# Attention a: separate bank rings for row maxima and exponentials, and another order of units

**Trace summary.** How to read it: one execution, slowest core, us unless ns; L and a number is a source line. 1 busy time by engine, 2 the same in 40 slices (tenths; PEclk the granted TensorE clock), 3 DMA queues, 4 the chain that set the end, 5 groups by cost and what they waited for, 6 DMA issues and landing times. The chain is left out here.

```text
span 822.5 us, 13056 instructions
## 1 busy us (share of the span) xinstructions
PE 715.3 (87%) x4932; PEld 491.8 (60%) x4932; DVE 485.0 (59%) x929; ACT 423.3 (51%) x814; POOL 135.7 (16%) x114
## 2 busy tenths in 40 slices
PE   4977888898876988997899999999999999768686
PEld 2763333333264877564576777776777778548475
DVE  6667666565076674435464646464656555675776
ACT  2542156556626864144364646464646565431685
POOL 4000010011303300000222222222222220231300
PEclk9986598899797995978899999999999999869899
DMA  7000000000009302001000000000010100000001
GB/s 239 1 1 1 2 1 1 2 3 1 2 1 233 121 0 68 14 1 26 14 14 15 14 14 15 14 14 18 10 24 4 26 1 2 1 1 1 0 1 52
DMA packets 11869, 19.96 MB, mean 24 GB/s; under 512 B 2432, under 2 KB 8832, under 8 KB 11488
## 3 DMA queue, kind: packets, MB, share of 16 engines
q1 hardware_dynamic: 11392, 18.28, 8.2%
q10 hardware_dynamic: 416, 0.85, 0.3%
HBM read 13.49 MB, written 1.05 MB: 18 GB/s over the span
## 5 line engine op out<-in xcount | busy, mean ns | idle before, releaser
L396 PE MATMUL banks<-k_hl,q_hl 128*128 128x512 f32 (+3 forms) x576 | 139.3, 369 | 7.1 <-DVE q_hl L1523 4.2
L445 DVE TENSOR_REDUCE nmax<-banks 128x1 f32<-128x256 f32 (+7 forms) x128 | 96.5, 754 | 83.0 <-PE banks L398 82.4
L471 ACT ACTIVATE prob_b<-banks,nmax 128x256 f32<-128x256 f32 (+7 forms) x128 | 94.8, 741 | 68.3 <-DVE nmax L445 67.0
L639 DVE TENSOR_REDUCE nmp<-banks 128x2 f32<-128x1024 f32 (+3 forms) x96 | 88.8, 955 | 51.0 <-PE banks L583 44.3
L396 PEld LDWEIGHTS banks<-k_hl,q_hl 128*128 128x128 f32 x576 | 95.1, 192 | 35.2 <-issue 17.0
L665 ACT ACTIVATE pT_a<-banks 128x1024 f32<-128x1024 f32 (+3 forms) x96 | 75.2, 811 | 59.8 <-PE banks L604 59.1
L463 ACT ACTIVATE pT_b<-banks 128x512 f32<-128x512 f32 (+2 forms) x96 | 52.0, 541 | 71.8 <-PE banks L407 71.5
L407 PE MATMUL banks<-ident,prob_b 128*128 128x128 f32 x576 | 86.1, 276 | 0.3 <-ACT pT_b L463 0.3
L1531 POOL TENSOR_TENSOR swp<-swp,sin 64x1024 f32<-64x1024 f32 x14 | 33.2, 2374 | 284.9 <-DMA swp<-xn 284.9
L420 PE MATMUL banks<-pT_b,c_tok 128*64 128x128 f32 x1152 | 77.3, 279 | 0.6 <-DVE oT_b L453 0.5
L420 PEld LDWEIGHTS banks<-pT_b,c_tok 128*64 128x64 f32 x1152 | 61.7, 137 | 11.3 <-issue 10.2
(11 more groups left out here) (255 smaller groups left out, 1223.5 us busy)
## 6 DMA issues: line engine op xcount, KB each, us to landing
swp<-xn SPq DMA_DIRECT2D x28, 128.0 KB, 2.3
w_ob<-in_L_attn_b_W_o SPq DMA_DIRECT2D x1, 2048.0 KB, 18.9
x<-in_L_attn_a_x SPq DMA_DIRECT2D x2, 512.0 KB, 5.9
w_fc<-in_L_ffn_w_fc SPq DMA_DIRECT2D x1, 1024.0 KB, 10.0
w_pr<-in_L_ffn_w_proj SPq DMA_DIRECT2D x1, 1024.0 KB, 12.4
w_qc<-in_L_attn_b_W_qc SPq DMA_DIRECT2D x1, 1024.0 KB, 8.6
w_idx<-in_L_attn_b_W_idx SPq DMA_DIRECT2D x1, 1024.0 KB, 5.0
out<-x SPq DMA_DIRECT2D x8, 128.0 KB, 1.8
```

The costliest lines, as they stand in the source:

```text
L396: ins = pe.matmul(out, q, kk[:, c0:c0 + n], start=(m == 0), stop=(m == len(ps) - 1 and not last))
L445: dve.tensor_reduce(k.nmax[:, qt_of[i], units[u][0] * hu + j:units[u][0] * hu + j + 1], scores_of(i), AX.X, ALU.max, negate=True).then_inc ...
L471: act.activation(probs_of(i, 0, nk), scores_of(i), ACT.Exp, bias=k.nmax[:, qt_of[i], h:h + 1], accum_out=k.den[:, qt_of[i], h:h + 1]).then ...
L639: dve.tensor_reduce(k.nmp[:, u % 2, ch, qt % 4, 2 * p:2 * p + 2], pair_of("max", i)[:, :, 0:n], AX.X, ALU.max, negate=True).then_inc(s("ma ...
```

**Timings so far.**

| | us |
|---|---|
| time, median of 3 runs (824.87 to 830.98) | 826.84 |
| the profiled execution's own time | 824.26 |
| its span | 822.5 |
| first reduction to the row maxima starts at | 62.42 |
| last copy of P V in this stage ends at | 227.20 |
| the last unit's maxima are copied from PSUM at | 214.69 |
| TensorE busy in the whole span | 715.3 |
| VectorE busy in the whole span | 485.0 |
| ScalarE busy in the whole span | 423.3 |

**Task.**

```python
q, k, v = split(x @ Wqkv)                       # 16 heads of 16 dims, S = 1024
scores = einsum('bhqd,bhkd->bhqk', q, k) * HD ** (-0.5)
scores = where(causal, scores, -1e9)
a = softmax(scores, axis=-1)
o = einsum('bhqk,bhkd->bhqd', a, v)
return o @ Wo
```

**Change tried.** Maxima get a ring of three single banks (0, 1, 2) and go one head at a time; exponentials and the turned maxima get a ring of two pairs (banks 3 to 6), two heads at a time; P V has bank 7 alone, and is multiplied in pieces of 256 queries, but for the first key tile of a unit. The four long units come first. `ordered()` is rewritten as a model that picks at each step what can begin first. The store of the maxima waits, in addition, until the unit before has begun its exponentials.

```diff
-    UNITS = [(0, 0), (1, 0), (1, 1), (1, 2), (1, 3), (0, 1), (0, 2), (0, 3)]
+    UNITS = [(1, 0), (1, 1), (1, 2), (1, 3), (0, 0), (0, 1), (0, 2), (0, 3)]
     SLOTS = 5
+    MAX_HEADS, MAX_BANKS = 1, (0, 1, 2)
+    EXP_HEADS, EXP_BANKS = 2, (3, 5)
...
-                    for p in range(2):
-                        self.maxes.append((u, qt, c, p, min(BANK, (qt + 1) * P - c * BANK)))
+                    for h in range(0, 4, self.MAX_HEADS):
+                        self.maxes.append((u, qt, c, h, min(BANK, (qt + 1) * P - c * BANK)))
...
+        self.values = []
+        for i, (_, kt, q0) in enumerate(self.tiles):
+            step = BANK // 2 if kt else BANK
+            self.values += [(i, a, min(a + step, BANK)) for a in range(q0, BANK, step)]
...
     def ordered(self):
-        out, m, e, t, n_tile = [], 0, 0, 0, 0
-        dve = act = 0.0
-        while m < len(self.maxes) or e < len(self.exps):
-            if t < len(self.UNITS) and m >= min(self.max_end[t] + 3, len(self.maxes)) and (t < 2 or n_tile >= self.tile_end[t - 2]):
-                out.append(("turn", t))
-                t += 1
-            u = self.exps[e][0] if e < len(self.exps) else None
-            ready = u is not None and u < t and m >= min(self.max_end[u] + 6, len(self.maxes))
...
+        out, m, e, t, v = [], 0, 0, 0, 0
+        pe = dve = act = 0.0
+        max_free, exp_free = [0.0] * len(self.MAX_BANKS), [0.0] * len(self.EXP_BANKS)
+        m_ready, m_in, exp_done, v_done, out_done = [], [], [], [], []
+        handoff = 0.2
+        while m < len(self.maxes) or e < len(self.exps) or v < len(self.values):
+            options = []
+            if m < len(self.maxes) and self.maxes[m][0] <= t + 1:
+                options.append((max(pe, max_free[m % len(max_free)]), 1, dve, "max"))
+            slot = (e + t) % len(exp_free)
+            if t < len(m_ready) and (t < 2 or v > self.value_end[self.tile_end[t - 2] - 1]):
+                options.append((max(pe, m_ready[t], exp_free[slot]), 0, 0.0, "turn"))
...
+            begin, _, _, kind = min((b + (0.0 if k != "value" or max(b, pe) + 0.4 < min(dve, act) else 0.3), p, f, k)
+                                    for b, p, f, k in options)
...
+            if kind == "max":
+                _, _, _, _, n = self.maxes[m]
+                pe = begin + 0.1 + n * self.MAX_HEADS / 4800
+                dve = max(dve, pe + handoff) + 0.17 + n * self.MAX_HEADS / 960
+                max_free[m % len(max_free)] = dve + handoff
...
-    def pair_of(kind, i):
-        at = 2 * (w.ring.index((kind, i)) % 3)
-        return k.ps[:, at:at + 2, :]
+    def max_banks(i):
+        at = w.MAX_BANKS[i % len(w.MAX_BANKS)]
+        return k.ps[:, at:at + w.MAX_HEADS, :]
+
+    def exp_banks(kind, i):
+        at = w.EXP_BANKS[w.exp_ring.index((kind, i)) % len(w.EXP_BANKS)]
+        return k.ps[:, at:at + w.EXP_HEADS, :]
 
     def turned(u):
-        return k.ps[0:8, 6 + u % 2, :]
+        return exp_banks("turn", u)[0:8, 0, :]
+
+    def summed():
+        return k.ps[:, 7, :]
...
-                free("max", i)
-                out = pair_of("max", i)
+                if i >= len(w.MAX_BANKS):
+                    pe.wait_ge(s("max"), i - len(w.MAX_BANKS) + 1)
+                out = max_banks(i)
...
-                if kt == 0 and u >= 2:
-                    pe.wait_ge(s("o_out"), u - 1)
...
+                    if kt == 0 and u >= 1:
+                        pe.wait_ge(s("o_out"), u)
                 for j in range(4):
-                    ins = pe.matmul(k.ps[32 * j:32 * j + 32, 6 + u % 2, q0:BANK], k.v_a[:, kt, 4 * g + j, :],
-                                    k.pT[:, i % w.SLOTS, j, 0:BANK - q0], start=(kt == 0), stop=last)
-                ins.then_inc(s("pv"), 1)
+                    ins = pe.matmul(summed()[32 * j:32 * j + 32, a:b], k.v_a[:, kt, 4 * g + j, :],
+                                    k.pT[:, i % w.SLOTS, j, a - q0:b - q0], start=(kt == 0), stop=(i + 1 == w.tile_end[u]))
+                if b == BANK:
+                    ins.then_inc(s("pv"), 1)
...
                 sp.wait_ge(s("m_row"), u + 1)
+                if u >= 1:
+                    sp.wait_ge(s("exp_scores"), w.exp_start[u - 1] + 1)
```

More of the change, by code:

```diff
@@ L513, in __init__ @@
                 self.tiles.append((u, kt, q0))
-                for p in range(2):
-                    self.exps.append((u, kt, p, q0))
+                for h in range(0, 4, self.EXP_HEADS):
+                    self.exps.append((u, kt, h, q0))
             self.tile_end.append(len(self.tiles))
+        self.values = []
+        for i, (_, kt, q0) in enumerate(self.tiles):
+            step = BANK // 2 if kt else BANK
+            self.values += [(i, a, min(a + step, BANK)) for a in range(q0, BANK, step)]
@@ L517, in __init__ @@
+        self.value_end = [n for n in range(len(self.values)) if self.values[n][2] == BANK]
+        self.per_tile = 4 // self.EXP_HEADS
         self.diagonal = [kt >= 4 * self.UNITS[u][0] for u, kt, _ in self.tiles]
         self.order = self.ordered()
-        self.ring = [x for x in self.order if x[0] in ("max", "exp")]
+        self.exp_ring = [x for x in self.order if x[0] in ("turn", "exp")]
     def ordered(self):
-        out, m, e, t, n_tile = [], 0, 0, 0, 0
-        dve = act = 0.0
-        while m < len(self.maxes) or e < len(self.exps):
-            if t < len(self.UNITS) and m >= min(self.max_end[t] + 3, len(self.maxes)) and (t < 2 or n_tile >= self.tile_end[t - 2]):
+        out, m, e, t, v = [], 0, 0, 0, 0
@@ new lines, in ordered @@
+        pe = dve = act = 0.0
[9 more added lines that the diff above has]
+                options.append((max(pe, m_ready[t], exp_free[slot]), 0, 0.0, "turn"))
+            if e < len(self.exps) and self.exps[e][0] < t:
+                u, tile = self.exps[e][0], e // self.per_tile
+                if tile < self.SLOTS or v > self.value_end[tile - self.SLOTS]:
+                    held = v_done[self.value_end[tile - self.SLOTS]] if tile >= self.SLOTS else 0.0
+                    options.append((max(pe, m_in[u], exp_free[slot], held - 0.5), 1, act, "exp"))
+            tile, a, b = self.values[min(v, len(self.values) - 1)]
+            if v < len(self.values) and (tile + 1) * self.per_tile <= e:
+                ready = exp_done[(tile + 1) * self.per_tile - 1] + (0.9 if self.diagonal[tile] else 0.0)
+                u, kt, q0 = self.tiles[tile]
+                if kt == 0 and a == q0 and u:
+                    ready = max(ready, out_done[u - 1])
+                options.append((max(pe, ready), 0, 0.0, "value"))
+            begin, _, _, kind = min((b + (0.0 if k != "value" or max(b, pe) + 0.4 < min(dve, act) else 0.3), p, f, k)
+                                    for b, p, f, k in options)
+            begin -= 0.3 * (kind == "value" and begin > pe)
+            begin = max(begin, pe)
+            if kind == "max":
[3 more added lines that the diff above has]
+                max_free[m % len(max_free)] = dve + handoff
+                out.append(("max", m))
+                m += 1
+                if m in self.max_end:
+                    dve += 0.6
+                    m_ready.append(dve + handoff)
+            elif kind == "turn":
+                pe = begin + 0.45
+                act = max(act, pe + handoff) + 0.6
+                exp_free[slot] = act + handoff
+                m_in.append(act + 3.0)
@@ L527, in ordered @@
                 out.append(("turn", t))
                 t += 1
-            u = self.exps[e][0] if e < len(self.exps) else None
-            ready = u is not None and u < t and m >= min(self.max_end[u] + 6, len(self.maxes))
-            blocked = m == len(self.maxes) or self.maxes[m][0] > t + 1
-            if ready and (act <= dve or blocked):
-                act = max(act, dve - 1.0) + 2 * (BANK - self.exps[e][3]) / 1200 + 0.25
+            elif kind == "exp":
+                n = (BANK - self.exps[e][3]) * self.EXP_HEADS
+                pe = begin + 0.1 + n / 4800
+                act = max(act, pe + handoff) + 0.17 + n / 1200
+                exp_free[slot] = act + handoff
+                exp_done.append(act + handoff)
@@ L534, in ordered @@
                 out.append(("exp", e))
                 e += 1
[L536 to L542, removed]
-            else:
-                dve += 2 * self.maxes[m][4] / 960 + 0.2
-                out.append(("max", m))
-                m += 1
+            else:
+                pe = begin + 0.05 + (b - a) / 600
+                v_done.append(pe + handoff)
+                out.append(("value", v))
+                v += 1
+                if b == BANK and tile + 1 in self.tile_end:
+                    act = max(act, pe + handoff) + 0.6
+                    out_done.append(act + handoff)
@@ L564, in _, with exp_slot @@
         def _(pe):
[L565 to L569, removed]
+            def exp_slot(kind, i):
+                n = w.exp_ring.index((kind, i)) - len(w.EXP_BANKS)
+                if n >= 0:
```

(62 more changed lines are left out.)

**Outcome.** Run time went up by 5.4%.

The changed kernel takes 870.75 us (median of 4 runs, 868.44 to 873.21) against 825.86 us: ratio 1.0536, 95% interval 1.0477 to 1.0595, about 45 us slower. In the profiled execution (870.82 us, span 868.8 us) the first reduction to the row maxima starts at 64.28 us and the last copy of P V ends at 271.06 us, so the stage grew from 165 to 207 us.

A forecast was written before the change was run, and what follows sets the result against it. Attention was taken as bounded between VectorE's floor of 121 us and TensorE's about 150 us; the stage was expected near 141 instead of 165 us, 24 us gained, so 803 us, range 786 to 824.

The forecast's parts named there:

- VectorE's price, 0.16 us for each of 96 more reductions: Attention row maxima: two reductions over 512 replace one over 1024, 15.6 us more, so VectorE's busy 88.8 becomes 104 us.
- The floor of 121 us: Attention stage if VectorE alone set it: 104 us of maxima, some 4 us small operations, 12.5 us behind the last maximum.
- A long unit (second half of the queries) is bound by TensorE and grows from 24 to about 27 us: Attention stage: TensorE, busy 22.64 of 24 us, gets added score and halved P V products, if nothing overlaps better.
- Four short units (first half of the queries) at 40% of a long one: Attention stage on TensorE: four short units at 40% of about 27 us, plus four long ones, make about 150 us.
- Sixteen further score products in a long unit, at 0.2 to 0.3 us each: TensorE in a long attention unit: these and the halved P V products bring it to about 27 us.
- The stage at 141 us, between VectorE's 121 and TensorE's 150: Whole attention stage, 165 us before, expected between the two engines' floors, near 141 us: 24 us gained.
- The strongest way to the other side: TensorE full at each step: added products and the single P V bank lengthen all eight units by 2 to 3 us: 845 us.
- The separate rings would let the two readers run on, 24 us gained: Score banks in attention: one shared ring lets a slow reader withhold banks; own banks and further lookahead gain 24 us.

**Why the prediction was wrong.**

803 us were forecast, in a range of 786 to 824; the kernel takes 870.75 us, where it took 825.86. The main cause: the change issues TensorE's score products for the row maxima one head at a time, and on the causal diagonal each is followed by its own mask. With the products of two heads issued together again, and the rest of the change as it is, the kernel took 832.78 us; and the kernel before, with nothing changed but that on the diagonal product and mask go head by head, took 885.71 us against 828.57.

- *VectorE's price, 0.16 us for each of 96 more reductions.* Right in size: a reduction over 512 took 686 ns, and all of them 100.6 us where 104 were forecast. But VectorE did not set the time; it idled 87.8 us in front of these reductions. The floor of 121 us that it was said to allow was too low besides: 12.5 us were counted behind the last maximum, from its copy out of PSUM, but from VectorE's last operation on the maxima to the end of the stage it was 25 us in the kernel before, and 17 in the changed one.
- *A long unit (second half of the queries) is bound by TensorE and grows from 24 to about 27 us.* Right for the last three, 27.7, 27.3 and 27.5 us. But 24 us was one stretch and not a unit cut from end to end: the four long units together took 100 us before and 104 us after.
- *Four short units (first half of the queries) at 40% of a long one*, 11 us each. This is the step that failed: they took 13.3, 25.2, 23.9 and 22.8 us. The three late ones had taken some 11 us each before, so the forecast gave them nothing to pay. In a long unit half of the products lie on the causal diagonal and have a mask, in a short unit all of them, so scaling a short unit from a long one hides just the work that got dearer.
- *Sixteen further score products in a long unit, at 0.2 to 0.3 us each*, as part of that step. There are no further products, 192 in the whole stage before and after; the change takes pairs apart. On the diagonal a head with its mask took 0.52 to 0.54 us for 384 columns, and two heads together had taken 0.58 us: splitting a pair nearly doubles its time, from 0.58 to 1.06 us. A product uses 64 rows of the array and two heads use the two halves; a pair's two products took 0.44 us, and one alone, with a mask over 128 rows behind it, took 0.43 to 0.44 us as well. The Trainium skill (TensorEngine Tiling (Array Packing), Tiling Modes, Key Properties) says that tiles run independently in parallel, and that a change of the tiling mode drains TensorE. The trace agrees with both, 0.58 against 1.06 us for two heads, but doesn't tell them apart.
- *The clock* was in no term of the sum, though the rows that the forecast used show 0.56 for the kernel before, from 66 to 92 us. Behind a run of single products with masks the granted clock fell from 1.00 to 0.50 (2.4 to 1.2 GHz) at about 174.4 us, and it stayed there through 72 us of short units in which TensorE was busy all the time. That is the larger part of the loss. With P V in whole pieces, the changed kernel took 14.0 and 12.8 us for a short unit at 1.00 and 20.7 us for one at 0.50; with heads issued together, it took 12.2 and 11.8 us at 1.00. With one more matmul ahead of each product of the short units, two of them took 22.2 and 21.8 us at 1.00, of which 7 us were the added work. So of the 11 to 13 us that each of three short units lost, an estimated 9 to 10 are the clock and 2 to 3 the longer issue. The Trainium skill (TensorE: Matmul & The Clock Gate, Part 1, What's actually happening) says that "the default state is throttled, and activity releases the throttle". The trace agrees in that added work over the whole array went with 1.00 in three of four short units (22.2 us in place of 25.2 for the second); but without it the profile has TensorE busy for 25.20 of 25.20 us at 0.50.
- *The stage at 141 us, between VectorE's 121 and TensorE's 150.* It lay below the forecast's own count for TensorE, by an overlap that had no price. TensorE was full: in the short units it was busy for 85.2 of 85.2 us, and the stage took 207 us.
- *The strongest way to the other side* was put at 845 us, by TensorE full at each step. It named the right engine, but had 2 to 3 us for each unit, from added products and the single P V bank, where three short units lost some 12 each.
- *The separate rings would let the two readers run on, 24 us gained.* Not seen. With the heads issued together, all else of the change, taken together, makes no difference beyond the interval: 1.0037 (0.9996 to 1.0078). The last three long units of that kernel take 27 to 29 us, where the kernel before took 23 to 27, with TensorE busy in 83 to 92% of four of the five ten-microsecond stretches between 120 and 170 us.

The unit order isn't the main cause: the changed kernel with the old order took 862.99 us, the kernel before with the new one 826.80 us. Open stays why the clock falls. Both kernels that alternate head by head leave one half of the array without a product and change between products and masks, and no run separates the two. Nor is a low clock theirs alone: the kernel before, with its pairs, was granted 0.56 from 66 to 92 us, in its first long unit, where TensorE was busy for 21.36 of 26 us.

**What to carry to other kernels.**

Where matmuls use a part of the array's rows, count TensorE's time by pairs that overlap, not by instructions, and look at what stands between the two of a pair: a full-height matmul there undid the overlap here. When a unit is scaled from another, scale its kinds of instructions one by one. If the engine that everything waits for is TensorE, price the change at both of its clocks.

**What the runs showed of the hardware.**

TensorE can be busy, by the profile, without a gap for 72 us and stay at 1.2 GHz (granted clock 0.50). Two products of 64 rows each, in the two halves of the array, took 0.44 us together where one took as much; with masks of 128 rows between them, two heads of 384 columns went from 0.58 to 1.06 us. The same kind of unit can run at either clock within one execution: with P V in whole pieces, short units of the changed kernel took 20.7 us at 0.50 and 14.0 us at 1.00, and two executions of that kernel came 19.5 us apart, with mean granted clocks of 0.857 and 0.882. Adding 64 matmuls, 28 us of work at full clock, hardly moved the time, a ratio to the kernel before of 1.0522 (1.0419 to 1.0625) where it was 1.0536: with them the clock was 1.00 in three of the four short units.
